# The row norm and the expert layer placed inside the rope attention's program, by halves of tokens

## The diff under test

The programs `post_norm` and `expert_ffn` and the class `PostNorm` are gone. Their work is issued by the rope attention's program, for tokens 0 to 511 mostly within its last loop steps, for tokens 512 to 1023 behind the loop, using the attention's PSUM banks as they come free. The expert weights are loaded when this program begins, and the constants are formed on POOL and PE in the early steps. The squared length of a token's x comes from its variance (D times var / (var + eps)) instead of from squares summed on ACT, and the shrinking of `x_tok` by `rest` goes from DVE to ACT. `chip.end_part()`, which clears the semaphores behind a barrier of all engines, stood between the attention and the experts and now stands ahead of the rope attention.

```diff
-def expert_ffn(chip, name="ex"):
...
-                sp.dma_start(weights[:, :, :], dram["expert_in"]).then_inc(loaded, 16)
...
-                    act.activation(x_square[:, :], chip.x_tok[:, t, :], ACT.Square,
-                                   accum_out=x_norm[:, t:t + 1]).then_inc(squared, 1)
...
-def post_norm(chip, name):       
...
 def rope_attention(chip, raw, late, name="ra"):
...
+            spare = raw.w[:, :, :, :].rearrange("p s h n -> p (s h n)")[:, RA_MIXED * HALF_TOK:]
+            proj = spare[:, 0:TILES * EX_WIDE].rearrange("p (t n) -> p t n", t=TILES)
...
             with nc.Block() as block:
+                @block.sync
+                def _(sp):
+                    sp.dma_start(weights[:, :, :], dram["expert_in"]).then_inc(ex_loaded, 16)
...
+                    for b in range(BATCH):
+                        sp.wait_ge(out_scaled, 2 * (b + 1))
+                        sp.dma_start(dram["out"][:, 2 * b:2 * b + 2, :], x_tok[:, 2 * b:2 * b + 2, :]).then_inc(stored, 16)
...
+                @block.gpsimd
...
+                    def norm_of_x(b):
+                        two = slice(2 * b, 2 * b + 2)
+                        pool.wait_ge(rstd_ready[IN], b + 1)
+                        pool.tensor_tensor(var_eps[:, IN, two], rstd[:, IN, two], rstd[:, IN, two], ALU.mult).then_inc(x_norm_ready, 1)
+                        pool.wait_ge(x_norm_ready, 2 * b + 1)
+                        pool.tensor_tensor(x_norm[:, two], var_eps[:, IN, two], mean_var[:, IN, two, 1], ALU.mult).then_inc(x_norm_ready, 1)
...
                 @block.tensor
...
                         elif p == STEPS:
-                            output(1, 0, last_banks[0], range(0, 6))
+                            output(1, 1, last_banks[1], range(0, 6))
...
+                        if p == 1:
+                            constants()
+                        if p == LAST:
+                            pe.wait_ge(out_read, 4)
+                            turn_x(0, flat(ps_o[:, :, :]))
+                        if p == STEPS:
+                            pe.wait_ge(proj_kept, 2)
+                            expert_project(1, ps_o)
                         if back:
                             scores(p - 1, 1)
                         if p == STEPS:
-                            output(1, 1, last_banks[1], range(0, 6))
+                            output(1, 2, last_banks[2], range(0, 6))
                         if back:
                             turn_attn(p - 1, 0, 0)
                         if new:
                             to_ctx(p, True)
                         elif p == STEPS:
-                            output(1, 2, last_banks[2], range(0, 6))
+                            output(1, 3, last_banks[3], range(0, 6))
+                        if p == LAST:
+                            pe.wait_ge(feat_ready, 1)
+                            turn_x(1, flat(ps_o[:, :, :]))
                         if back:
                             turn_attn(p - 1, 0, 1)
                         if new:
                             to_ctx(p, False)
                         elif p == STEPS:
-                            output(1, 3, last_banks[3], range(0, 6))
+                            pe.wait_ge(proj_kept, 4)
+                            output(1, 0, last_banks[0], range(0, 6))
                         if back:
                             context(p - 1, 0)
                             turn_attn(p - 1, 1, 0)
+                        if p == LAST:
+                            pe.wait_ge(feat_ready, 2)
+                            expert_project(0, ps_o)
...
                     for t in range(4):
                         output(1, t, last_banks[t], range(7, 8)).then_inc(out_made, 1)
+                    pe.wait_ge(ex_tables, 48)
+                    pe.wait_ge(exp_ready, 4 * STEPS)
+                    turn_picked(0, flat(ps_s[0][:, :, :]))
+                    expert_out(0, ps_s[1])
+                    expert_out(1, ps_s[0])
+                    pe.wait_ge(t_kept, 4 * STEPS)
+                    turn_x(2, flat(ps_t[:, :, :]))
+                    pe.wait_ge(c_kept, STEPS)
+                    turn_x(3, ps_c[:, :])
+                    pe.wait_ge(out_read, 8)
+                    expert_project(2, in_two(ps_z[:, :]))
+                    expert_project(3, ps_o)
+                    turn_picked(1, ps_q[0])
+                    expert_out(2, in_two(ps_q[1][:, :]))
+                    expert_out(3, ps_t)
...
                 @block.scalar
...
+                        if p == STEPS - 1:
+                            write_feat(0, ps_o[:, :, :])
...
+                        if p == STEPS - 1:
+                            write_feat(1, ps_o[:, :, :])
                         if back:
                             keep_turned(p - 1, 1, 0)
+                    gate_exps(0)
+                    keep_picked(0, ps_s[0][:, :, :].rearrange("p a b -> p (a b)"))
+                    shrink_x(0)
+                    write_feat(2, ps_t[:, :, :])
+                    write_feat(3, turned(ps_c[:, :]))
+                    gate_exps(1)
+                    keep_picked(1, ps_q[0])
+                    shrink_x(1)
...
                 @block.vector
...
                         if new:
                             rotate(p, 0)
+                        if p == 2:
+                            keep_const()
+                        if p == STEPS - 1:
+                            scale(IN, 0, scaled)
+                            scale(IN, 1, scaled)
+                        if p == STEPS:
+                            keep_proj(0, ps_o)
                         if back:
                             normalise(p - 1, 0, 0)
                             normalise(p - 1, 0, 1)
+                        if p == STEPS:
+                            keep_proj(1, ps_o)
...
+                        if p == STEPS - 2:
+                            dve.wait_ge(out_read, 4)
+                            for t in range(4):
+                                stats(IN, t)
+                            aggregates(IN, 0, 1, 2, 3)
                     last_banks = [ps_o[:, 0, :], ps_q[0][:, 0:D], ps_q[1][:, 0:D], ps_z[:, 0:D]]
+                    score_experts(0)
+                    pick_expert(0)
                     for t in range(4):
                         add_output(1, t, last_banks[t], 5 + t)
-    post_norm(chip, "ran")
+                    for b in (2, 3):
+                        for t in (2 * b, 2 * b + 1):
+                            dve.wait_ge(out_read, t + 1)
+                            stats(IN, t)
+                        aggregates(IN, 2 * b, 2 * b + 1)
+                    mix(0, ps_s[1])
+                    scale(IN, 2, scaled)
+                    scale(IN, 3, scaled)
+                    mix(1, ps_s[0])
+                    end_stats(0)
+                    end_stats(1)
+                    keep_proj(2, in_two(ps_z[:, :]))
+                    scale(OUT, 0, out_scaled)
+                    keep_proj(3, ps_o)
+                    score_experts(1)
+                    scale(OUT, 1, out_scaled)
+                    pick_expert(1)
+                    mix(2, in_two(ps_q[1][:, :]))
+                    end_stats(2)
+                    mix(3, ps_t)
+                    end_stats(3)
+                    scale(OUT, 2, out_scaled)
+                    scale(OUT, 3, out_scaled)
...
 def block_2(chip):
...
         bi_mamba(chip, late)
+        chip.end_part()
         rope_attention(chip, raw, late)
...
-PARTS = [mamba2, block_2, expert_ffn]
+PARTS = [mamba2, block_2]
```

More of the change, by code:

```diff
@@ L83, in in_turn @@
     return then_wait
[L86 to L153, removed]
@@ L2192 @@
 RA_WIDE_R = RA_CQ + RA_TURN + CTX
+EX_E, EX_S, EX_H = 8, 8, 8
+EX_ES = EX_E * EX_S
+EX_WIDE = 2 * EX_ES + EX_E
 class RopeWeights:
@@ L2583, in rope_attention @@
             out_made, out_read = sem("out_made"), sem("out_read")
+            weights = sb("ex_weights", [P, KD, EX_WIDE])
+            away = sb("ex_away", [P, KD, 2, EX_E])
+            dots = sb("ex_dots", [P, KD, EX_WIDE])
+            down = sb("ex_down", [EX_ES + EX_E, D])
+            center = sb("ex_center", [P, EX_E])
+            slope = sb("ex_slope", [P, EX_E])
+            const = sb("ex_const", [P, EX_WIDE])
+            spare = raw.w[:, :, :, :].rearrange("p s h n -> p (s h n)")[:, RA_MIXED * HALF_TOK:]
@@ new lines, in rope_attention @@
+            proj = spare[:, 0:TILES * EX_WIDE].rearrange("p (t n) -> p t n", t=TILES)
+            square = sb("ex_square", [P, TILES, EX_ES])
+            x_norm = sb("ex_x_norm", [P, TILES])
+            score = sb("ex_score", [P, TILES, EX_E])
+            dist = sb("ex_dist", [P, TILES, EX_E])
+            gate = sb("ex_gate", [P, TILES, EX_E])
+            key = sb("ex_key", [P, TILES, EX_E])
+            best = sb("ex_best", [P, TILES])
+            rest = sb("ex_rest", [P, TILES])
+            best_key = sb("ex_best_key", [P, TILES])
@@ new lines, in _, with root @@
+                @block.gpsimd
```

(130 more changed lines are left out.)

249 lines of the change are left out of this document (60 added, 189 removed).

## What the kernel has to compute

```python
x = _layernorm(x + _L1_xattn_ref(x, ctx_512, ...))      # rope attention, 16 heads
x = _layernorm(x + _L1_ffn_ref(x, ...))                 # experts

def _L1_ffn_ref(x, ...):
    x_diff = x[:, None, :, :] - select_mean_diff[None, :, None, :]
    x_diff = x_diff / jnp.linalg.norm(x_diff, axis=3, keepdims=True)
    cont = jnp.einsum('nds,bntd->bnts', select_weight, x_diff) ** 2
    gate = jax.nn.sigmoid(imp_slope[None, :, None] * (cont.sum(axis=-1) - imp_center[None, :, None]))
    sel_scale, sel_idx = gate.max(axis=1)[..., None], gate.argmax(axis=1)
    debias, bias, upd, dgn = (jnp.take(w, sel_idx, axis=0) for w in (debias_w, bias_w, lora_update, lora_degen))
    mod_x = jnp.einsum('btdh,btd->bth', upd, x - debias)
    mod_x_bias = bias + jnp.einsum('btdh,bth->btd', dgn, mod_x)
    return (1.0 - sel_scale) * x + sel_scale * mod_x_bias
```

## The kernel as it stood

| | before |
|---|---|
| time, median of 3 runs | 1491.2 us |
| profiled execution, its time | 1490.43 us |
| profiled execution, its span | 1488.7 us |
| PE busy | 1388.7 us (93%) |
| DVE busy | 1079.9 us (73%) |
| ACT busy | 977.7 us (66%) |
| POOL busy | 785.1 us (53%) |
| HBM mean traffic | 28 GB/s |

### Its profile

How to read it: one execution, slowest core, us unless ns; L and a number is a source line. 1 busy time by engine, 2 the same in 40 slices (tenths; PEclk the granted TensorE clock), 3 DMA queues, 4 the chain that set the end, 5 groups by cost and what they waited for, 6 DMA issues and landing times. The chain is left out here.

```text
span 1488.7 us, 23639 instructions
## 1 busy us (share of the span) xinstructions
PE 1388.7 (93%) x7384; PEld 910.5 (61%) x7384; DVE 1079.9 (73%) x1735; ACT 977.7 (66%) x2075; POOL 785.1 (53%) x629
## 2 busy tenths in 40 slices
PE   6799999999999997987999999999998999999974
PEld 2577777887787774534555535554557655566553
DVE  4576666777766668587999988899986666565536
ACT  6677777767777752498988957998962354544421
POOL 5578787877887764105988920798983000000011
PEclk9899999999999999998999999999999999999985
DMA  7111011111111002001000000300002000000001
GB/s 271 35 36 35 31 33 35 36 36 29 35 35 35 28 7 71 1 0 64 1 1 1 1 0 8 123 1 1 1 12 84 20 1 1 1 1 1 1 1 35
DMA packets 19629, 42.75 MB, mean 29 GB/s; under 512 B 4604, under 2 KB 7876, under 8 KB 18788
## 3 DMA queue, kind: packets, MB, share of 16 engines
q1 hardware_dynamic: 19556, 41.83, 8.6%
HBM read 40.58 MB, written 1.05 MB: 28 GB/s over the span
## 5 line engine op out<-in xcount | busy, mean ns | idle before, releaser
L1108 POOL TENSOR_TENSOR m2h_G<-m2h_G,m_cb 128x768 f32<-128x768 f32 x128 | 233.6, 1825 | 75.1 <-ACT m2h_G L1150 75.0
L1310 DVE SCALAR_TENSOR_TENSOR m2h_conv<-m2h_ps_x,m_vec,m2h_conv 128x506 f32<-128x506 f32 (+2 forms) x192 | 143.0, 745 | 113.4 <-ACT m2h_conv L1160 105.0
L1150 ACT ACTIVATE m2h_G<-m2h_ps_diff,m_minus_cum_tok 128x256 f32<-128x256 f32 (+1 forms) x512 | 173.8, 423 | 30.3 <-PE m2h_ps_diff L1226 29.9
L1981 POOL TENSOR_TENSOR fmr_state<-fmr_state,fmr_c_row 128x512 f32<-128x512 f32 x128 | 159.5, 1275 | 26.9 <-DVE fmr_state L2042 26.9
L1981 POOL TENSOR_TENSOR bmr_state<-bmr_state,bmr_c_row 128x512 f32<-128x512 f32 x128 | 159.8, 1277 | 22.8 <-DVE bmr_state L2042 22.8
L117 POOL TENSOR_SCALAR ran_ln_var_eps<-ran_ln_mean_var 128x2 f32<-128x2 f32 x4 | 1.0, 255 | 284.9 <-DVE ran_ln_mean_var L110 284.9
L2101 PE MATMUL fmr_ps_y<-fmr_state,ident 128*128 128x512 f32 x256 | 127.4, 598 | 0.2
L2101 PE MATMUL bmr_ps_y<-bmr_state,ident 128*128 128x512 f32 x256 | 126.7, 595 | 0.2
L1193 PE MATMUL m2h_ps_out<-m_wo,m2h_hidden 128*128 (+1 forms) x512 | 121.0, 379 | 0.1
L2042 DVE TENSOR_TENSOR_SCAN fmr_state<-fmr_decay,fmr_ps_inp 128x512 f32<-128x512 f32 x96 | 110.2, 1199 | 12.3 <-PE fmr_ps_inp L2089 8.7
L2042 DVE TENSOR_TENSOR_SCAN bmr_state<-bmr_decay,bmr_ps_inp 128x512 f32<-128x512 f32 x96 | 110.3, 1200 | 9.6 <-PE bmr_ps_inp L2089 6.2
(11 more groups left out here) (386 smaller groups left out, 3539.7 us busy)
## 6 DMA issues: line engine op xcount, KB each, us to landing
m_w<-in_m_w SPq DMA_DIRECT2D x64, 256.0 KB, 2.6
raw_w<-in_ra_w SPq DMA_DIRECT2D x8, 768.0 KB, 5.4
m_wo<-in_m_wo SPq DMA_DIRECT2D x1, 4096.0 KB, 16.9
m2s_factors<-in_L_ffn_factors SPq DMA_DIRECT2D x1, 2048.0 KB, 7.9
raw_w_r<-in_ra_w_r SPq DMA_DIRECT2D x8, 176.0 KB, 3.4
x_feat<-in_x_feat SPq DMA_DIRECT2D x1, 1024.0 KB, 4.9
x_tok<-in_x_tok SPq DMA_DIRECT2D x1, 1024.0 KB, 20.8
bm_w_xz<-in_fm_w_xz SPq DMA_DIRECT2D x1, 1024.0 KB, 5.6
```

Of the source, the lines that this page charges most:

```text
L1108: pool.tensor_tensor(G[:, q, b, :, :], G[:, q, b, :, :], chip.m2_cb[:, 2 * half + b, :].unsqueeze(1).to_broadcast([P, 2, M2_BLOCKS]), ALU. ...
L1150: e = act.activation(G[:, q, b, h, lo:hi], ps_diff[:, n % 2, lo:hi], ACT.Exp, bias=chip.m2_minus_cum_tok[:, 4 * half + 2 * b + j, h, bass. ...
L1310: m = dve.scalar_tensor_tensor(out=out, in0=ps_x[:, :].rearrange("p (b t) -> p b t", b=2)[:, :, 0:SEQ - back], scalar=chip.m2_vec[:, bass. ...
L1981: pool.tensor_tensor(state[:, j, :], state[:, j, :], c_row[:, S % 2, :], ALU.mult).then_inc(read_ready, 1)
```

## Timing with the edit

Run time went down by 1.3%.

The changed kernel takes 1472.83 us, the median of 4 runs (1469.35 to 1473.32), against 1491.18 us (1490.83 to 1491.75) before. The ratio is 0.9872, with a 95% interval of 0.9854 to 0.9889, a saving of 18.4 us. The profiled execution took 1472.43 us, with a span of 1470.6 us; the span before was 1488.7 us.

The account below looks back on a forecast made before the run. The prediction took PE to bound the loop, with a chain of waiting engines behind it. A saving of 21 us, less about 4 of work, 2 to 3 of waits and 1.5 for the barrier, gave net 13: 1478 us, 1471 to 1485 in 8 of 10.

Parts of the forecast that it names:

- What bounds the kernel: In the attention's loop PE sets the time, busy 20.00 of 20.00 us; behind it engines wait for one another.
- The stretch behind the loop, 29.5 us forecast: Behind the last attention product: estimates of what must stay there sum to 29.5 us, from 50.6, a saving of 21.
- Work added in the loop, 4 us forecast: On PE in the attention's loop: turns, two projections and constants add about 4 us.
- Waits in the loop, 2 to 3 us forecast: In the attention's loop: 2 to 3 us of waits where DVE's scalings come ahead of rotations and normalising.
- The barrier ahead of the attention, 1.5 us forecast: Ahead of the attention: the barrier gives back about 1.5 us of the saving.
- The way to a slower time: Last two loop steps: PE waits for features, its clock halves, kernel about 1498 us; slower by over 0.2% had chance 0.03.
- Loads, constants and row norms: Behind the loop: loading of weights and constants leave the end, with the program boundary; no separate size given for them.

## Looking back

### Why the time fell by more than was predicted

The prediction had 1478 us, a saving of 13 us; the kernel takes 1472.8 us, a saving of 18.4 us (ratio 0.987). Its direction and its sum for the end were right. Of the terms that it charged against the saving one was not paid, and a second was not paid in the profiled execution.

**Main cause.** The stretch behind the last attention product fell from 50.6 to 29.5 us, while the loop grew by only 3.4 us. The largest single piece of this is that the norm, turn, projection and scoring of the first half run under the attention's loop, where TensorE sets the time and the other engines have room. With only that half put back behind the loop the kernel took 1479.7 us: 6.9 of the 18.4 us are lost again. In the trace it takes 9.6 us off the stretch behind the loop, and the loop pays 2.96 us for it. The rest is spread: with the loads and constants also put back it took 1481.5 us, with the scoring of all 8 tiles at once also put back 1484.3 us. This last kernel, one program in place of three with nothing moved into the loop, stands 7.4 us below the kernel before that was run beside it (1491.6 us). The boundary ahead of the experts, 2.01 us for ScalarE, has gone there. The barrier ahead of the attention, added to the kernel before by itself, gave 3.9 us (ratio 0.9972, 0.9961 to 0.9984). But in its trace 1.0 us came back at the boundary ahead of the experts, which the one program does not have, and 1.6 us in projections that met a higher clock, so the 3.9 us are not simply a share of the 7.4. They are not explained in full. The steps of 1.8 and 2.8 us between neighbours are smaller than their intervals can tell apart.

**What bounds the kernel.** The prediction had TensorE (PE) full in the loop and a chain of waits behind it. That held: 20.00 of 20.00 us busy in the loop at a clock of 1.00, before and after, and 10.66 of 25.6 us at 0.57 in the end.

**The stretch behind the loop, 29.5 us forecast.** It measured 29.5 us, from 50.6 us. But single terms missed and made up for each other. Additions and stats (the means and variances of a token's features) took 3.4 us (4 forecast), the mix and the scaling up to the next turn 1.6 (2.5), turning and projecting 5.9 (5), copying, scoring and picking 5.8 (4.5), turning and product 3.9 (3.5), mixes, stats and scalings up to the last pair 4.7 (6), the last scaling and store 4.2 (4). That the sum came out to the tenth is luck in part. One wait was not foreseen: VectorE stood 6.56 us at the first half's exponential, because ScalarE had it queued behind its last copies of the attention. ScalarE was free in between: it had been idle for 3.60 us when its next copy began at 1434.28 us, and the scores were ready at 1432.62 us. The Trainium skill, page "PSUM — Partial Sum Buffer", section "Engine vs sequencer instructions", says that the queues of ScalarE and VectorE are strictly first in, first out; the trace agrees, with 6.56 us. Issued ahead of ScalarE's last two copies of turned attention, the exponential gave 1.0 us.

**Work added in the loop, 4 us forecast.** The added products cost 3.39 us: from the first rotation to the last product it is 265.89 us, and was 262.50.

**Waits in the loop, 2 to 3 us forecast: this step failed.** There were none. VectorE's scalings (1.38 us for four tiles) did come ahead of a rotation, but PE had the products of a whole projection and the turns to do, and its added time is that of its added products (3.08 us for the first half, 0.43 us for the constants) to within 0.12 us.

**The barrier ahead of the attention, 1.5 us forecast: this step missed.** PE does stand still for 1.0 us more. But the attention's first rotation, which comes 62.72 us behind the end of the scan ahead of it in the kernel before, comes 62.19 us behind it in the profiled execution of the changed kernel, a gain of 0.5 us. There the low clock fell on products ahead of a wait of TensorE for VectorE, which took up what they lost; the prediction had no term for this. In the other five kernels with the same barrier the distance was 62.28 to 63.96 us, so the barrier's price there ran from a gain of 0.5 to a loss of 1.2 us. What decides between these was not found, so the gain is luck. The waits of 2.5 us and about 2 us for the barrier, with 0.6 us of products, are the 5 us between the forecast and the profiled execution. Where the barrier alone was added, the time fell by 3.9 us: in its trace the later boundary cost 1.03 in place of 2.01 us and the projections behind it 3.57 in place of 5.18 us, and 1.4 us of the difference stood ahead of the barrier, which stays open.

**The way to a slower time.** The clock would have had to fall in the last loop steps. It stayed at 1.00 from 1400 to 1444 us.

**Loads, constants and row norms.** The prediction counted the first two among what leaves the end. They do, by 3.2 us of waiting in the trace, but the time fell by only 1.8 us. In the two profiled executions 1.45 us were lost against that at an earlier place, which the loads and constants do not touch. The squares on ScalarE, in whose place the variance came, had ended at 1455.7 us in the kernel before, and were first needed at 1464.6 us. So by this trace nothing of the saving is theirs; no run put them back alone.

### What to carry to other kernels

Where a pipelined loop is bound by one engine and a serial chain of all engines follows it, the half of the chain whose input is ready early can go into the loop; the price is the bounding engine's own added work (2.96 us here), the gain what the chain loses (9.6 us). Put each operation of the moved work at the place in its engine's queue where its input is ready, not behind the loop's last copies (1.0 us here). A barrier is priced by the whole time and not by the pause that it shows: here the pause was 1.0 us longer, and the kernel with the barrier alone was 3.9 us faster. And a difference of 1 to 2 us between two profiled executions is looked for ahead of the edit too: here 1.45 us of one stood there.

### What the runs showed of the hardware that was not expected

The place of TensorE's low stretch ahead of the attention differed between kernels with the same barrier, and with it the time of what follows. All six kernels with the barrier show the same pause of TensorE (PE) of 2.06 us. In the profiled executions of three of them the granted clock was 0.67 to 0.77 from 1115 to 1120 us, right behind the pause, a mixture of its two levels of 1.2 and 2.4 GHz, and the attention's first rotation came 62.2 to 62.3 us behind the end of the scan. In those of the other three it was 1.00 there and 0.69 to 0.84 from 1130 to 1135 us, and the rotation came 63.8 to 64.0 us behind it. So the place is worth about 1.5 us here, and the pause alone does not set it. Early, the low clock made 48 products take 12.21 us in place of 10.60, but PE's wait for VectorE behind them fell from 3.54 us (kernel before) to 1.98 us (changed kernel); the 16 products behind that wait took 3.62 in place of 4.87 us.

The Trainium skill, page "TensorE: Matmul & The Clock Gate", section "HAM oscillation — how this bites in real kernels", says that waits between groups of products send TensorE back to the low clock, so that the next group starts cold. The trace agrees: in the kernel before the granted clock was 1.00 up to 1440 us, fell to 0.68 from 1440 to 1444 us, where PE was busy for 1.21 of 4 us, and was 0.50 from 1444 to 1460 us, across a wait of 4.97 us for the expert weights. The 24 products from 1457.57 us on took 5.18 us. With the barrier alone the wait was 3.81 us; the 8 products right behind it took 2.18 us in both kernels, but from 1456 to 1460 us the clock was 1.00, and the 24 products took 3.57 us.

The cost of a program boundary went with what it cleared: 2.01 us for ScalarE with the semaphores of all programs since the last clearing, 1.03 us when a part of them had been cleared ahead. That the number of semaphores is the reason is read from the code; no run varied it alone.
